# The narrow one-hots of two sorts made by GpSimd instead of VectorE

### What does this kernel compute?

```python
src = jnp.concatenate([_s, _d, _loop])     # 53125 edges
dst = jnp.concatenate([_d, _s, _loop])
_o = jnp.argsort(dst, stable=True)
...
scores = jnp.einsum('ehd,ehd->eh', q[src], k[dst]) / jnp.sqrt(...)
m = jax.ops.segment_max(scores, dst, num_segments=n)
e = jnp.exp(scores - m[dst])
z = jax.ops.segment_sum(e, dst, num_segments=n)
p = e / jnp.maximum(z[dst], 1e-16)
out = jax.ops.segment_sum(v[src] * p[:, :, None], dst, num_segments=n)
```

### Which lines change?

The narrow one-hot of each column is made by GpSimd, in sixteen buffers instead of eight. VectorE signals a new semaphore when a batch's places are complete, GpSimd waits for it and makes the batch's narrow one-hots by the same operation on the same operands; before a buffer is written again it waits for the matmul that read it. VectorE makes only the wide one-hots, still in eight buffers. TensorE waits for both as before.

```diff
@@ -204,6 +204,7 @@
 SB = 8
 BCOLS = 20
 RADIX = 56
+NARROWS = 16
 MAGIC = 1.5 * 2.0 ** 23
 BIG = 1e30
 
@@ -326,7 +327,7 @@
     dup = sb(nc, ctx, f"dup{e}", [P, 2, BCOLS])
     junk = sb(nc, ctx, f"junk{e}", [P, 2, P], F16)
     place = sb(nc, ctx, f"place{e}", [P, 2, 6, BCOLS])
-    narrow = sb(nc, ctx, f"narrow{e}", [P, 8, 128], F16)
+    narrow = sb(nc, ctx, f"narrow{e}", [P, NARROWS, 128], F16)
     wide = sb(nc, ctx, f"wide{e}", [P, 8, SLOTS], F16)
     first = sb(nc, ctx, f"first{e}", [P, 4 + PARTS, T])
     hot = sb(nc, ctx, f"hot{e}", [P, 2, PARTS + 1, 128])
@@ -347,6 +348,7 @@
          "raw0", "raw_in", "rows_out", "made", "made2", "s", "turned", "lanes_ok", "pairs", "hist_mm", "hist_ok", "sum_mm", "scanned", "based",
          "rows_ok", "s_mm", "lk_mm", "dup_ok", "got_ok", "picked", "hl_ok", "placed", "narrow_ok", "wide_ok", "perm_mm",
          "marks_hot", "mark_mm", "mark_ok", "pen_out", "last_out", "last_in", "carry_out", "carry_in", "back_mm", "minus_ok"))
+    placed_all = c.sem(f"placed_all{e}")
     rows_in = [c.sem(f"rows_in{b}{e}") for b in range(2)]
     s_bank, lk_bank, acc = bank[0:2], bank[2:4], bank[4]
     NB = len(BATCHES)
@@ -408,6 +410,14 @@
         for u in range(4):
             pool.affine_select(out=notless[:, u * P:(u + 1) * P], in_=notless[:, u * P:(u + 1) * P], compare_op=ALU.is_ge,
                                fill=0.0, base=0, pattern=[[1, P]], channel_multiplier=-1).then_inc(made, 1)
+        pool.wait_ge(lanes_ok, 2)
+        for b, (lo, hi) in enumerate(BATCHES):
+            pool.wait_ge(placed_all, b + 1)
+            for j in range(lo, hi):
+                if j >= NARROWS:
+                    pool.wait_ge(perm_mm, j - NARROWS + 1)
+                pool.tensor_scalar(narrow[:, j % NARROWS, :], wide_iota[0:P, 0:128], place[:, b % 2, 3, j - lo:j - lo + 1],
+                                   code[:, j:j + 1], ALU.is_equal, ALU.mult).then_inc(narrow_ok, 1)
 
     def vector(dve):
         then = in_order(dve, s)
@@ -520,11 +530,10 @@
             then(dve.tensor_scalar(q[:, 3, :], q[:, 3, :], MAGIC, None, ALU.subtract))
             then(dve.scalar_tensor_tensor(out=q[:, 4, :], in0=q[:, 3, :], scalar=-float(W), in1=q[:, 2, :], op0=ALU.mult, op1=ALU.add))
             then(dve.scalar_tensor_tensor(out=q[:, 5, :], in0=q[:, 1, :], scalar=float(W), in1=q[:, 4, :], op0=ALU.mult, op1=ALU.add))
+            dve.sem_inc(placed_all, 1)
             for j in range(n):
                 if lo + j >= 8:
                     dve.wait_ge(perm_mm, lo + j - 7)
-                dve.tensor_scalar(narrow[:, (lo + j) % 8, :], wide_iota[0:P, 0:128], q[:, 3, j:j + 1], code[:, lo + j:lo + j + 1],
-                                  ALU.is_equal, ALU.mult).then_inc(narrow_ok, 1)
                 dve.tensor_scalar(wide[:, (lo + j) % 8, :], wide_iota[0:P, :], q[:, 5, j:j + 1], None, ALU.is_equal).then_inc(wide_ok, 1)
 
         rows_of(0)
@@ -657,7 +666,7 @@
             for j in range(lo, hi):
                 pe.wait_ge(narrow_ok, j + 1)
                 pe.wait_ge(wide_ok, j + 1)
-                pe.matmul(acc[:, 0:SLOTS], narrow[:, j % 8, :], wide[:, j % 8, :], start=(j == 0),
+                pe.matmul(acc[:, 0:SLOTS], narrow[:, j % NARROWS, :], wide[:, j % 8, :], start=(j == 0),
                           stop=(j == ECOLS - 1)).then_inc(perm_mm, 1)
 
         k = m = 0
```

### Where does the old version spend its time?

One profiled execution on the slowest core, in us unless ns is written; L12 is line 12 of the kernel. 1 busy time (PEld: TensorE's weight loads), 2 busy tenths in 40 slices (PEclk: granted clock), 3 DMA queues, 4 the chain that ended last, 5 costly groups with the idle time before them and its releaser, 6 DMA issues. The chain is left out here.

```text
span 5878.2 us, 67494 instructions
## 1 busy us (share of the span) xinstructions
PE 4135.4 (70%) x16628; PEld 2893.2 (49%) x16628; DVE 3885.1 (66%) x7602; ACT 1355.2 (23%) x5316; POOL 2022.0 (34%) x1980
## 2 busy tenths in 40 slices
PE   3776366477787658477787755787787385777698
PEld 3443343255555446345555533555555264666476
DVE  8899898388888745458888863888886322333222
ACT  0332132122222122022222211222221122232122
POOL 0000000166566310236655521656562205774000
PEclk9767566768777778687777767777777695555799
DMA  0210120255555400145555624555554200111100
GB/s 22 70 61 27 37 65 21 74 170 160 154 155 159 84 11 0 49 132 158 157 152 158 152 47 127 160 154 158 156 155 89 61 0 8 10 9 6 33 0 22
DMA packets 184893, 503.17 MB, mean 86 GB/s; under 512 B 48565, under 2 KB 69440, under 8 KB 183555
## 3 DMA queue, kind: packets, MB, share of 16 engines
q0 software_dynamic: 128512, 387.54, 24.7%
q1 hardware_dynamic: 56043, 111.68, 6.4%
HBM read 466.06 MB, written 33.00 MB: 85 GB/s over the span
## 5 line engine op out<-in xcount | busy, mean ns | idle before, releaser
L838 POOL DMA_INDIRECT G_x<-table,idx x1464 | 1488.5, 1017 | 1279.5 <-PE bank L863 641.1
L863 PE MATMUL bank<-G_x,E_x 128*125 128x264 f32 x2928 | 1039.3, 490 | 180.5 <-DVE agg L993 174.2
L863 PEld LDWEIGHTS bank<-G_x,E_x 128*125 128x125 f32 x2928 | 692.3, 243 | 420.8 <-issue 260.6
L855 PE MATMUL bank<-ktab,ET_x 125*128 x1464 | 613.3, 510 | 66.1 <-ACT ET_x L1051 41.8
L918 DVE TENSOR_TENSOR prod_x<-G_x,bank 128x512 f32<-128x512 f32 x732 | 497.3, 679 | 220.2 <-DMA G_x<-table,idx 192.2
L983 DVE TENSOR_TENSOR G_x<-G_x 128x512 f32<-128x512 f32 x732 | 497.9, 680 | 0.0
L925 DVE TENSOR_REDUCE score_x<-prod_x 128x16 f32<-128x512 f32 x732 | 493.7, 674 | 1.0
L1051 ACT COPY ET_x<-bank 125x128 f32<-125x128 f32 x732 | 191.8, 262 | 969.3 <-PE bank L848 958.3
L1733 POOL DMA_INDIRECT G_r<-rtable,idx_f x356 | 361.5, 1015 | 151.5 <-issue 97.2
L855 PEld LDWEIGHTS bank<-ktab,ET_x 125*128 125x128 f32 x1464 | 301.7, 255 | 141.4 <-issue 124.8
L993 DVE TENSOR_TENSOR agg<-agg,bank 125x264 f32 x732 | 302.9, 414 | 98.0 <-issue 78.7
(11 more groups left out here) (520 smaller groups left out, 7268.7 us busy)
## 6 DMA issues: line engine op xcount, KB each, us to landing
G_x<-table,idx POOLq DMA_INDIRECT x1464, 3.7
table<-out_t SPq DMA_DIRECT2D x75, 224.0 KB
b_r_e<-edge_rows_e SPq DMA_DIRECT2D x21, 610.4 KB
b_code_e<-edge_rows_e SPq DMA_DIRECT2D x42, 273.4 KB
b_r_f<-edge_rows_f SPq DMA_DIRECT2D x14, 610.4 KB
b_code_f<-edge_rows_f SPq DMA_DIRECT2D x28, 273.4 KB
G_r<-rtable,idx_f POOLq DMA_INDIRECT x356, 2.4
Hin<-park SPq DMA_DIRECT2D x2, 2800.0 KB
```

What stands on the lines that cost most here:

```text
L838: pool.indirect_dma_start(G[:, n % RING, i, 0:ROW], None, table, bass.IndirectOffsetOnAxis(ap=idx[:, W * n + i:W * n + i + 1], axis=0)).th ...
L855: pe.matmul(kx[n % 2][:, 0:D], ET[:, n % 2, :], ktab[:, bass.ds(at, 1), :].rearrange("p o n -> p (o n)"), start=True, stop=True).then_inc( ...
L863: mm = pe.matmul(out_bank[n % 2][0:P, 0:ZC], E[:, n % ERING, :], G[:, n % RING, i, D:CELL], start=(i == 0), stop=(i == W - 1))
```

### How fast was the old version?

| | us |
|---|---|
| median of 3 runs (5867.68 to 5883.34) | 5874.23 |
| the profiled execution | 5879.94 |
| its span | 5878.2 |
| PE busy in the span | 4135.4 |
| DVE busy | 3885.1 |
| POOL busy | 2022.0 |
| ACT busy | 1355.2 |

### What was predicted before the run?

VectorE was taken to bound both sorts; a batch's loop would take 11 to 13 us against 10.6, about 1.6 us more in some 35 full batches, 56 us, giving 5930 us, range 5815 to 6030.

### Faster or slower?

The kernel now needs 0.83% more time.

The kernel with the change took 5925.51 us (median of 8 runs, 5919.34 to 5931.85) against 5876.66 us before (8 runs): a ratio of 1.0083, with a 95% interval of 1.0072 to 1.0094, 49 us slower.

The account below looks back on a forecast made before the run.

Parts of the forecast that it names:

- VectorE bounds the sorts before the change: Both sorts: VectorE makes a narrow one-hot of 308 ns and a wide one of 340 ns for each of 713 columns.
- taking the narrow one-hots off it frees time: Column loops of the sorts: 0.23 us a column off VectorE, 164 us over 713 columns, most of it not on the path.
- the permutation start when it did before: Column loop of a batch: TensorE's permutation still starts 4.2 us in; with GpSimd free of charge the loop takes about 9.0 us.
- an estimated 0.4 us: GpSimd's narrow one-hot with two operands per partition, estimated from its nearest operation of 291 ns with one input.
- The two engines were to work in turn: Column loop: GpSimd alternates with VectorE's wide one-hots, 20 x 0.25 + 12 x 0.4 = 9.8 us before the last wide one.
- 1 to 3 us more in the row work: Row work behind the column loop: the other eight narrow one-hots on GpSimd cut into it, another 1 to 3 us.
- The sum: Loop of a batch: 9.8 us plus 1 to 3, given as 11 to 13 us against 10.6, about 1.6 us more.
- The interference itself: Sorts: a two-port VectorE tensor_scalar and a GpSimd operation exclude each other for a whole instruction, according to the skill page.
- the forecast of 56 us: Both sorts: about 1.6 us more in each of some 35 full batches, 56 us; chance of slower 0.60.

### Why was the prediction right in its time and wrong in its way?

The main cause of the 49 us: GpSimd needs 18.1 us for the twenty narrow one-hots of a batch, against batches of 19.4 us before the change, with TensorE's `look`, `same` (the lookup and the counting of equal destinations) and the permutation still to follow. TensorE takes its work in a fixed order and passes the delay on, until VectorE waits 4.61 us a batch for a free buffer of a wide one-hot. Two runs show it. With GpSimd's operation cut to half of its elements (783 to 569 ns at the shortest), and all else kept, the two sorts ended at 1008.8 us instead of 1087.3; before the change they ended at 1038.1. With twenty buffers for the wide one-hots the wait for the permutation fell from 99.6 to 4.2 us in the first sort and the kernel took 5849.9 us instead of 5925.5. How the 18.1 us divide is less sure: twenty times the shortest operation is 15.7 us, and the other 2.4 us are time in which GpSimd is held up, mostly while VectorE makes row one-hots.

- VectorE bounds the sorts before the change, and taking the narrow one-hots off it frees time: held. Its columns fell by 2.8 us a batch, and with only every second narrow one-hot on GpSimd the kernel took 5848.4 us, faster than the 5872.8 of the kernel before beside it.
- The prediction had the permutation start when it did before, 4.2 us into the column loop. This step failed. It starts 6.45 us in, where it was 4.28, because the last narrow one-hots of the batch before hold up TensorE, and `look` and `same` stand behind them in its order. VectorE waits 4.61 us a batch instead of 1.00. With twenty buffers for the wide one-hots that wait was nearly gone (4.2 us in the whole first sort); a part of it came back as 61.7 us of waiting for the results of `same`.
- GpSimd's operation was put at an estimated 0.4 us, from an operation of 291 ns. This term was mis-sized by a factor of two: the shortest takes 783 ns and the mean 918. The operation it was taken from has one input and no operand per partition. Without the multiplication by the second operand the narrow one-hot falls to 593 ns, and with 64 elements to 569.
- The two engines were to work in turn, so that VectorE's twenty wide ones and twelve narrow ones of GpSimd add up, with 1 to 3 us more in the row work. VectorE was not held up like that: its first eight wide ones took 2.49 us beside GpSimd instead of about 2.1 (seven starts 0.25 us apart and the 0.34 us of the last), and all work outside the columns 9.02 us instead of 8.75. It is GpSimd that waits: its operation beside the row one-hots took up to 2.4 us. The sum was also rounded up: 9.8 us and 1 to 3 more are 10.8 to 12.8, in the middle 1.2 us above the 10.6 of the loop before, and not the 1.6 that was multiplied by 35 batches (42 us, and not 56).
- The interference itself, which no row had shown, is there. With GpSimd's operations added to the kernel before, and nobody waiting for them, the kernel took 5912.0 us instead of 5872.8. That is more than the 5865 to 5900 us that were given for it if only the length of the operation counted. GpSimd worked there almost without a pause, so the figure cannot be carried over. In the kernel after, 2.4 us of GpSimd's 18.1 and 0.27 us of VectorE's row work are its visible part on the path. The path passes each of them once in two batches, so they make 1.2 + 0.14 us a batch, somewhat more than the 1.08 us by which the batch grew in the first sort. Without interference the change might thus have come out about even, by this estimate from the trace; no run took the interference away alone, and how the 49 us divide between the operation's own length and the interference stays open. A shorter operation would not have lost: with 569 ns GpSimd was still held up (796 ns on average), and the sorts ended before the old ones.
- The page "SBUF — State Buffer" of the Trainium skill, section "Who interferes with whom", says that a VectorE operation in a two-port mode, or with two SBUF inputs beside a GpSimd operation that reads SBUF, and the GpSimd operation exclude one another, and that reductions do not contend. In the run with nobody waiting, the trace agrees in who is hit: 176 to 348 and 179 to 313 ns for place operations, 674 unchanged for the reduction. The same section of the Trainium skill has the engine that comes second block for the whole instruction of the other. The trace of the kernel after differs in how much: VectorE lost about 0.4 us over eight wide one-hots, while GpSimd's operations beside them took about 0.87 us each (the first four of the batch 3.48 us). The measurement decides.

So the forecast of 56 us met the 49 us by luck, by errors that cancel: an operation taken as half as long as it is, a permutation that was to start on time, and a price for taking turns on VectorE that it did not pay. Had 0.4 us been right, the kernel would most likely have been faster, since at 569 ns the sorts already ended 29 us sooner than before the change.

### What carries over to other kernels?

Before work moves to a slower engine, ask not only whether that engine has idle time but by when each piece of its work is needed: here it had the whole batch to itself, and was still late for the consumer's fixed order two steps on. Look at the buffers on both sides of the matmul: the narrow one-hots had sixteen, and it was the eight wide ones that ran out. Take the price of an operation on the new engine from one with the same operands, and move only as much as fits into the period: half of the columns gained 24 us where all of them lost 49. And try the plain remedy first: twenty buffers for both one-hots, with nothing moved, gained 35 us, against 24 with half of the columns on GpSimd and 23 with all of them there and twenty wide buffers.

### What was not expected of the hardware?

GpSimd's operation of 125 x 128 f16 with two operands per partition takes at least 783 ns, against 308 on VectorE; half of the elements save only 214 ns, and dropping the second operation saves 190. VectorE's small operations of 20 elements on SBUF take up to twice their time (176 to 348 ns on average) beside a GpSimd that works almost without a pause, while the long row one-hots of 2500 elements hardly change (865 to 870 ns). Beside those, one operation of GpSimd can take up to 3.0 us. In two batches of that kernel, the old one with GpSimd's operations added, the pairs of one-hots on VectorE fell into step with GpSimd's operations, one pair every 0.77 us instead of 0.48.
